# Last token group dense, two routed phases of three and two groups, 384-column logits

**Profile.** The page is one execution under the profiler, slowest core; times in us unless marked ns, Lnnn a source line. Parts: engine busy times, 40 slices in busy tenths (PEclk is TensorE's granted clock), DMA queues, the critical chain, the costliest instruction groups (busy, mean ns, idle before and its releaser), DMA issues.

```text
span 779.7 us, 13864 instructions
## 1 busy us (share of the span) xinstructions
PE 669.3 (86%) x4528; PEld 523.5 (67%) x4528; DVE 509.7 (65%) x1160; ACT 323.9 (42%) x604; POOL 277.3 (36%) x268
## 2 busy tenths in 40 slices
PE   5889995967899997499999999999999988999970
PEld 4569994967888887475444444444488987888860
DVE  7976767466555859837666666665967575556663
ACT  1234453211344443113676667666523212444430
POOL 0125652053704237153102543220280367006075
PEclk9999997567799999799999999999998799999995
DMA  8899100013556655055545456500400143457565
GB/s 316 296 341 339 53 0 1 0 69 108 174 178 204 202 163 152 26 152 103 93 76 108 97 97 121 79 21 17 196 11 1 44 147 128 130 164 236 159 202 188
DMA packets 60695, 101.24 MB, mean 130 GB/s; under 512 B 10732, under 2 KB 51212, under 8 KB 59864
## 3 DMA queue, kind: packets, MB, share of 16 engines
q1 hardware_dynamic: 48920, 78.86, 34.4%
q0 software_dynamic: 6912, 18.88, 7.6%
q10 hardware_dynamic: 4800, 2.66, 2.0%
HBM read 65.75 MB, written 49.80 MB: 148 GB/s over the span
## 4 chain that ended last, share of the span: by engine, by line
PE 65%; DVE 21%; issue 6%; DMA 3%; ACT 2%; POOL 1%; SPq 0%; POOLq 0%; DVEq 0%; ACTq 0%
PE PS L1588 10%; PE PS L1590 8%; PE PS L1589 8%; PE PS L1941 8%; PE PS L1916 5%; PE PS L1925 5%; PE PS L1837 3%; PE PS L1949 3%; PE PS L2032 2%; PE PS L1722 2%; DVE stats L1077 2%; PE PS L1758 2%; PE PS L1737 2%; DVE MX L1501 2%; PE PS L1735 1%
## 5 line engine op out<-in xcount | busy, mean ns | idle before, releaser
L1501 DVE TENSOR_REDUCE MX<-PS 128x2 f32<-128x576 f32 x144 | 108.6, 756 | 61.1 <-PE PS L1925 60.1
L885 ACT ACTIVATE PR<-PS 96x768 f32<-96x768 f32 x144 | 115.9, 807 | 56.1 <-PE PS L1916 55.5
L611 POOL DMA_INDIRECT gb<-results,posI x72 | 73.6, 1023 | 135.0 <-DMA results<-yb 114.5
L602 POOL DMA_INDIRECT slots<-xaug,posI x72 | 71.6, 994 | 98.6 <-DVEq L1265 77.9
L1941 PE MATMUL PS<-PR,VA 128*32 128x288 f32 x768 | 66.9, 423 | 0.6 <-ACT yr L919 0.6
L1925 PE MATMUL PS<-KS,QS 48*128 48x288 f32 x288 | 54.3, 373 | 7.6 <-DVE MX L1501 6.0
L1916 PE MATMUL PS<-QS,KS 50*96 50x384 f32 x288 | 59.7, 412 | 1.0 <-DMA QS<-scrM 0.6
L1398 DVE TENSOR_TENSOR xsl<-PS,xsh 128x512 fp32r<-128x512 f32 x58 | 40.0, 691 | 29.0 <-ACT xsh L788 28.6
L628 POOL TENSOR_TENSOR ql<-qf,qh 128x288 fp32r<-128x288 f32 x24 | 19.1, 800 | 108.5 <-ACT qh L856 108.3
L1916 PEld LDWEIGHTS PS<-QS,KS 50*96 50x96 f32 x288 | 23.2, 157 | 49.0 <-ACT PR L885 24.8
L794 ACT ACTIVATE sgr<-PS 128x256 f32<-128x256 f32 x58 | 22.4, 386 | 80.8 <-PE PS L1590 80.8
(11 more groups left out here) (310 smaller groups left out, 1869.2 us busy)
## 6 DMA issues: line engine op xcount, KB each, us to landing
xg<-slots SPq DMA_DIRECT2D x58, 256.0 KB, 3.5
results<-yb SPq DMA_DIRECT2D x58, 256.0 KB, 2.3
slots<-in_pads SPq DMA_DIRECT2D x2, 3712.0 KB, 25.2
results<-in_pads SPq DMA_DIRECT2D x2, 3712.0 KB, 35.4
QS<-scrH SPq DMA_DIRECT2D x28, 144.0 KB, 4.5
W1raw<-in_w SPq DMA_DIRECT2D x2, 1920.0 KB, 9.6
W0raw<-in_w SPq DMA_DIRECT2D x1, 3456.0 KB, 12.2
scrH<-qh SPq DMA_DIRECT2D x8, 432.0 KB, 2.5
```

Of the source, the lines that this page charges most:

```text
L602: pool.indirect_dma_start(slots[:, :], row_at(ap=posI[:, c, j:j + 1], axis=0), xaug[:, j, :], None, bounds_check=NTILE * P - 1, oob_is_err ...
L611: pool.indirect_dma_start(gb[L][:, j % NGB, c, :], None, results[:, :], row_at(ap=posI[:, c, j:j + 1], axis=0), bounds_check=NTILE * P - 1 ...
L885: A_(PR[0:KT, ca:cb + 1:cb - ca, :], PS[0:KT, b:b + 2, 0:CW], ACT.Exp).then_inc(s["e_exp"], 1)
L1501: V.tensor_reduce(MX[:, hf, z:z + NSH // 2 + 1:NSH // 2], PS[:, b:b + 2, 0:POS], AX_X, ALU.max).then_inc(s["e_mx"], 1)
```

**Timings so far.**

- time, median of 3: 786.66 us (783.21 to 786.96)
- the profiled execution, its time / its span: 781.46 / 779.7 us
- TensorE (PE) busy: 669.3 us, 86%
- VectorE (DVE) busy: 509.7 us, 65%
- ScalarE (ACT) busy: 323.9 us, 42%
- GpSimd (POOL) busy: 277.3 us, 36%
- granted clock of TensorE, mean: 0.922
- one scatter / one gather on GpSimd, of 72 each: 994 / 1023 ns, with 300 ns between two
- chain that ended last: PE 65%, DVE 21%, issue 6%, DMA 3%

**Task.**

```python
# layer 0
scores = sigmoid(x @ router_weight.T)
# the better of two groups of four experts, and in it the top 2
topk_w = topk_w / (topk_w.sum(-1) + 1e-20)
comb = (one_hot(topk_idx, E) * topk_w[..., None]).sum(1)
y = einsum('tei,eih->teh', silu(g) * u, w_down)
return einsum('teh,te->th', y, comb) + shared
# layer 1
topw, topi = top_k(sigmoid(xf @ gate_w.T + lb_bias), 2)
for e in range(E):
    m = topi == e
    wmean = (topw * m).sum() / maximum(m.sum(), 1)
    out = out + where(m.any(-1)[:, None], mlp(xf, e) * wmean, 0)
out = out + shared
```

**Change tried.** The logits come out transposed, experts as partitions and 384 tokens as columns, are copied by ScalarE to SBUF and turned back by three small transposes. The counts that come ahead of a tile are formed on VectorE by shifted additions (`run0`, `run1`), so that a ranking is two matmuls. The routed phases have 3 and 2 groups, 25 and 19 expert tiles, 22 pairs. The last group goes through all 8 experts (`gate_up_all`, `down_all`), its outputs weighted by `dw` (zero where an expert isn't chosen) and added to `h` from PSUM. Fillers (`fill`, matmuls whose results nobody reads) stand ahead of and in the logits of layer 0 and ahead of its first pair.

```diff
-PHG = (2, 3, 1)
+PHG = (3, 2)
-NPAIR = (sum(PTL) + 1) // 2
+NPAIR = sum(PTL) // 2
-COMBINE = [15, 16, 17, 18, 19, 20, 27, 28, 29, 30] + [NPAIR + 2] * 8
+COMBINE = list(range(18, 27)) + [NPAIR + 7, NPAIR + 8, NPAIR + 9] + [NPAIR + NE + LAG] * (NSP - 12)
+WARM_R = 24
@@ VectorE, select
+            own(V.tensor_tensor(run0[:, RPAD:RPAD + nj, :], sel[:, a:a + nj, :], sel[:, a - 1:a + nj - 1, :], ALU.add))
+            src, dst = run0, run1
+            for k in (2, 4, 8):
+                if k < nj:
+                    own.settle()
+                    own(V.tensor_tensor(dst[:, RPAD:RPAD + nj, :], src[:, RPAD:RPAD + nj, :], src[:, RPAD - k:RPAD - k + nj, :], ALU.add))
+                    src, dst = dst, src
@@ VectorE, chosen_experts
+            def accumulate_all(n):
+                b = 4 + 2 * (n % 2)
+                dve.wait_ge(s["u_dn"], G + n + 1)
+                dve.wait_ge(s["u_acc"], G + n)
+                for t in range(GT):
+                    hj = h[:, DG * GT + t, :]
+                    ins = V.scalar_tensor_tensor(out=hj, in0=PS[:, b + t // 2, (t % 2) * D:(t % 2) * D + D], scalar=dw[:, t, n:n + 1], in1=hj, op0=ALU.mult, op1=ALU.add)
+                ins.then_inc(s["u_acc"], 1)
@@ TensorE, the logits of a group
-                for k in range(KC):
-                    M(all_, xTh[:, k, z], rwx[L][:, k, :], start=(k == 0), stop=False)
-                for k in range(KC):
-                    ins = M(high, xTl[:, k, z], rwx[L][:, k, 0:NE], start=False, stop=(k == KC - 1))
+            split3(PS[0:NE, bank, 0:GW], [(rwh[L][:, k], rwl[L][:, k], xTh[:, k, ds(g * GW, GW)], xTl[:, k, ds(g * GW, GW)]) for k in range(KC)])\
+                .then_inc(s["f_lg"], 1)
@@ TensorE, router_back
+                ins = nc.tensor.transpose(PS[:, bank, c:c + NE], lgT[:, b, t * P:t * P + P], ident[0:NE, 0:NE])
+        def fill(n, bank):
+            for _ in range(n):
+                M(PS[:, bank, 0:GW], W_h[0][:, 0:P], W_h[0][:, P:P + GW], start=True, stop=True)
@@ TensorE, rank
-                M(r, lt[:, :], sel[:, a:a + n + 1, :], start=True, stop=False)
-                for j in range(n):
-                    M(r[:, j + 1:n + 1, :], ones[:, :], sel[:, a + j:a + j + 1, :].broadcast_to([P, n - j, NE]), start=False, stop=(j == n - 1))
+            rows = (run1 if NJ[ph] <= 4 or NJ[ph] > 8 else run0)[:, RPAD + NJ[ph] - 1, :]
+            M(r[:, 0:NE], lt[:, :], rows, start=True, stop=True)
+            return M(r[:, NE:2 * NE], ones[:, :], rows, start=True, stop=True)
@@ TensorE, chosen_experts
+            def gate_up_all(n):
+                wait(pe, s["u_mul"], U + n - 1)
+                xs = [(xTh[:, c, DG * GW:TOK], xTl[:, c, DG * GW:TOK]) for c in range(KC)]
+                for u in range(2):
+                    Wh, Wl = w_part(W_h[L], L, u), w_part(W_l[L], L, u)
+                    ins = split3(PS[:, 2 * u + n % 2, 0:GW], [(Wh[:, n, c], Wl[:, n, c], *xs[c]) for c in range(KC)])
+                ins.then_inc(s["u_gu"], 1)
+            def down_all(n):
+                pe.wait_ge(s["u_al"], U + n + 1)
...
+                for t in range(GT):
+                    c = slice(t * P, t * P + P)
+                    ins = split3(PS[:, 4 + 2 * (n % 2) + t // 2, (t % 2) * D:(t % 2) * D + D], [(ahd[:, n % 2, c], ald[:, n % 2, c], Dh[:, n], Dl[:, n])])
+                ins.then_inc(s["u_dn"], 1)
...
             pe.wait_ge(s["u_mul"], UB[L] + HALVES[L] * NG)
+            if L == 0:
+                fill(WARM_R, 0)
             rows(0)
...
+                else:
+                    gate_up_all(i - NPAIR)
...
+            for n in range(2, NE + LAG):
+                if n < NE:
+                    gate_up_all(n)
+                down_all(n - LAG)
@@ TensorE, in order
-        prep(0, lambda g: 2 + g % 2 * 2)
         pe.wait_ge(s["w_split0"], NG)
+        fill(8, 7)
+        prep("c", 0)
```

More of the change, by code:

```diff
@@ L37 @@
 HALVES = (1, 2)
-UB = (0, NG * HALVES[0])
-GB = (0, NG)
-PHG = (2, 3, 1)
+UB = (0, NG + NE)
+GB = (0, NG + NE)
+PHG = (3, 2)
 NPH = len(PHG)
@@ L46 @@
 T0 = [sum(PTL[:n]) for n in range(NPH)]
-PARTS = ((0,), (1, 2))
+DG = sum(PHG)
+NSP = DG * GT
+SX = (1, NJ[0] + 2)
+SXD = SX[1] + NJ[1]
+RPAD = 8
 CUT = NJ[0]
-NPAIR = (sum(PTL) + 1) // 2
+NPAIR = sum(PTL) // 2
 NTILE = 2 * NPAIR
@@ L158, in build @@
     rw = [keep(f"rw{x}", [P, KC, NE]) for x in range(2)]
-    rwx = [keep(f"rwx{x}", [P, KC, 2 * NE], F32R) for x in range(2)]
+    rwh = [keep(f"rwh{x}", [P, KC, NE], F32R) for x in range(2)]
+    rwl = [keep(f"rwl{x}", [P, KC, NE], F32R) for x in range(2)]
     lt = keep("lt", [P, P])
@@ L284, in build @@
     sel = seq("sel", [P, NT + NPH, NE], cur=ak)
-    ranks = seq("ranks", [P, NT - CUT + len(PARTS[1]), NE], cur=ak)
+    run0 = seq("run0", [P, RPAD + KTMAX, NE], cur=ak)
+    run1 = seq("run1", [P, RPAD + KTMAX, NE], cur=ak)
+    ranks = seq("ranks", [P, 2 * NE], cur=ak)
+    dw = seq("dw", [P, GT, NE], cur=ak)
     more = seq("more", [P, NE, KTMAX], cur=ak)
@@ L324, in build @@
         assert max(wr[0], dense[0]) <= last_raw
+    xl_at = base0 + 4 * (NT * D + KC * TOK)
+    dk = [xl_at]
+    sgd = seq("sgd", [P, 2, GW], cur=dk)
+    aad = seq("aad", [P, 2, GW], cur=dk)
+    assert dk[0] <= xl_at + 4 * DG * GW
+    dk = [xl_at + 4 * TOK]
+    ahd = seq("ahd", [P, 2, GW], F32R, cur=dk)
+    ald = seq("ald", [P, 2, GW], F32R, cur=dk)
+    assert dk[0] <= xl_at + 4 * (TOK + DG * GW)
     def srt_part(n):
@@ L760, in high, with logits @@
             A_(xTh[:, :, ds(g * GW, GW)].rearrange("p k (t c) -> p t k c", t=GT), group_ps(bank).rearrange("p t (k c) -> p t k c", k=KC), ACT.Copy).then_inc(s["n_hi"], 1)
+        def logits(L, g):
+            act.wait_ge(s["f_lg"], L * NG + g + 1)
+            A_(lgT[:, g % 2], PS[0:NE, 6, 0:GW], ACT.Copy).then_inc(s["f_lgT"], 1)
         def sigmoid(L, part):
             z = (slice(0, CUT), slice(CUT, NT))[part]
-            act.wait_ge(s["f_raw"], 2 * L + part + 1)
-            A_(sc[:, z, :], sc[:, z, :], ACT.Sigmoid).then_inc(s["f_sig"], 1)
+            if L == 0:
+                act.wait_ge(s["f_lgt"], (PHG[0], NG)[part])
+                A_(sc[:, z, :], PS[:, 7, 0:NT * NE].rearrange("p (j e) -> p j e", e=NE)[:, z, :], ACT.Sigmoid).then_inc(s["f_sig"], 1)
+            else:
+                act.wait_ge(s["f_raw"], part + 1)
+                A_(sc[:, z, :], sc[:, z, :], ACT.Sigmoid).then_inc(s["f_sig"], 1)
         def shared_experts(L):
@@ L806, in result, with unit @@
                 A_(yb[L][:, q % NYR], PS[:, 6 + q % 2, :].rearrange("p (a d) -> p a d", a=2), ACT.Copy).then_inc(s[f"r_ye{q % 2}"], 1)
+            U, G = UB[L] + HALVES[L] * NG, GB[L] + NG
+            def unit(n):
+                act.wait_ge(s["u_gu"], U + n + 1)
+                A_(sgd[:, n % 2], PS[:, n % 2, 0:GW], ACT.Silu).then_inc(s["u_silu"], 1)
+                act.wait_ge(s["u_mul"], U + n + 1)
+                wait(act, s["u_dn"], G + n - 1)
+                A_(ahd[:, n % 2], aad[:, n % 2], ACT.Copy).then_inc(s["u_ah"], 1)
             row_high(0)
@@ L818, in chosen_experts @@
                     row_high(i + 2)
+                if i >= NPAIR:
+                    unit(i - NPAIR)
+            for n in range(2, NE):
+                unit(n)
         def prep(L, bank):
@@ L826, in prep @@
                     std(REST, GT)
+                if g:
+                    logits(L, g - 1)
                 if g == 3:
@@ L830, in prep @@
                     sigmoid(L, 0)
+            logits(L, NG - 1)
             sigmoid(L, 1)
@@ L1173, in low, with raw_scores @@
                             xTh[:, :, ds(g * GW, GW)].rearrange("p k (t c) -> p t k c", t=GT).bitcast(F32), ALU.subtract).then_inc(s["n_lo"], 1)
-        def raw_scores(L, part):
+        def raw_scores(part):
             z, n = ((slice(0, CUT), CUT), (slice(CUT, NT), NT - CUT))[part]
[L1178 to L1185, removed]
+            dve.wait_ge(s["f_lgt"], NG + (PHG[0], NG)[part])
+            V.tensor_tensor(sc[:, z, :], PS[:, 7, 0:NT * NE].rearrange("p (j e) -> p j e", e=NE)[:, z, :],
+                            lb1[:, :].unsqueeze(1).broadcast_to([P, n, NE]), ALU.add).then_inc(s["f_raw"], 1)
         def choose_groups(part):
@@ L1231, in select @@
             own.settle()
-            for ph in PARTS[part]:
-                ins = V.tensor_scalar(sel[:, J0[ph] + ph:J0[ph] + ph + NJ[ph], :], t1[:, J0[ph]:J0[ph] + NJ[ph], :], 1.5, None, ALU.is_lt)
-                ins.then_inc(s["f_sel"], 1)
+            own(V.tensor_scalar(sel[:, SX[part]:SX[part] + n, :], t1[:, z, :], 1.5, None, ALU.is_lt))
+            own.settle()
+            a, nj = SX[part], NJ[part]
+            own(V.tensor_tensor(run0[:, RPAD:RPAD + nj, :], sel[:, a:a + nj, :], sel[:, a - 1:a + nj - 1, :], ALU.add))
+            src, dst = run0, run1
+            for k in (2, 4, 8):
+                if k < nj:
+                    own.settle()
+                    own(V.tensor_tensor(dst[:, RPAD:RPAD + nj, :], src[:, RPAD:RPAD + nj, :], src[:, RPAD - k:RPAD - k + nj, :], ALU.add))
```

(127 more changed lines are left out.)

83 lines of the change are left out of this document (45 added, 38 removed).

**After the run.** Run time went down by 5.0%.

The changed kernel takes 746.52 us (median of 4, 742.27 to 749.61) against 785.68 us (783.21 to 786.96): the ratio is 0.9501, 95% interval 0.944 to 0.9563. Its profiled execution took 744.2 us and has a span of 742.4 us, 37.3 us less than before.

What follows compares the result with a forecast made beforehand. TensorE was taken to set the pace in both expert stages, except for ranking in the shared-expert stages and gathers at layer ends. Savings of 14 + 5 - 5 + 16 + 6 = 36 us gave 751 us, 8 times in 10 between 740 and 765.

Steps and rivals of the forecast that it cites:

- Ahead of the pairs of layer 0: Layer 0 before its first pair: 14 us saved by ranking, dropped third placement, fillers and wider logits, less about 2 for 24 fillers.
- Ahead of the pairs of layer 1: Layer 1 before its pairs, warmer at 0.92 and TensorE mostly busy: only the ranking itself goes, 5 us saved.
- The swap of seven pairs for eight units: Expert stages: seven fewer pairs give 23.2 us, eight dense units cost 25.6; 2.5 us lost per layer, 5 in all.
- The strongest rival: Dense units chained at 6 us each, 22 us more per layer, clock gives 7 less: about 795 us; slower had 0.02.
- The end: After layer 1's last pair: of 23 us with TensorE empty about 7 stay, 16 saved, as the dense group needs no gathers.
- The row preparation of layer 0: Layer 0's row preparation, 32 us with 21.11 of TensorE: gathers no longer pace it, 6 us saved.

**Why the prediction was right.**

Foretold were 751 us, a range of 740 to 765 and "faster" with 0.96; the kernel took 746.5 us against 785.7. That the total came so close is partly luck. Five terms made up the 36 us foretold; against the profiles they missed by 2.8 us too much (layer 0 ahead of its pairs), 6.6 too little (the same in layer 1), 2.2 too little (the swap of pairs for units), 2.5 too much (the end) and 5.4 too much (row preparation), and 3.2 us came in attention, which was no term.

**The main cause.** The largest part of the gain comes from two routed phases in place of three together with the dense last group: alone, with the old logits and ranking and no fillers, they took 758.6 us against 787.9 on the same chip, 29.3 us less. Most of this comes from the phases: two phases of three groups with nothing dense took 765.6 us against 789.5, 23.9 us less (17 by the ratio, 19.3 by the spans), as there are 25 pairs for 29 in each layer, one placement less, and shared stages 6.3 and 2.9 us shorter. Its end, though, is 33.4 us, 9.7 longer than before. The dense group mends that: from the last expert matmul to the last output 10.2 us, where the kernel before took 23.7, since the last group is added from PSUM and no row of it has to be stored, gathered and added. It costs 14.8 and 15.0 us of expert work for this and gets back 23.2 at the end and 6.3 behind layer 0, so that it is about even in the profiles, and 13 us ahead by the ratios (0.9614 against 0.9782); how much it adds to the smaller number of phases stays open between the two. The short ranking by shifted additions and the 384-column logits bring 17.7 us more, to 740.9. The fillers take back between 2.5 (spans of the profiled executions) and 9 us (ratios): without them the ratio is 0.9386 against 0.9501.

The chain of waits at the end of the kernel before shows what the last group had to go through, a store and then, behind the gathers, the last one's landing:

```profile
756.69 3.48 DMA results<-yb
...
772.12 2.81 DMA gb<-results,posI
```

**Ahead of the pairs of layer 0** (foretold 14 us saved: 10 by the ranking, 3 by the dropped third placement, 3 by fillers and logits, less 2 for the 24 fillers ahead of the first pair): the first pair starts at 189.5 us instead of 200.7, 11.2 saved. All its sizes were off, and the errors partly cancelled. The ranking matmuls shrank by 2.4 us at the first ranking and 5.1 at the second, but the shared-expert stage became only 5.1 us shorter by them (43.4 to 38.3 us; 1.9 us in the changed kernel against itself with the old ranking put back), and not 10. Fewer phases with the dense group gave 7.1 us of the stage and not 3. The wide logits gave 5.1 and the first 16 fillers 1.0, foretold together as 3 (the kernel these are counted from, with narrow logits and the new ranking, started its shared expert 1.7 us later than the one before it). And the 24 fillers cost 5.4 us and not 2: they were priced low because the scatters were thought to fill the stage, but the first rows were there when the last shared matmul ended.

**Ahead of the pairs of layer 1** (foretold 5 us, "only the ranking itself goes", since the clock was at 0.92 there): measured 11.6 us, 1.2 in the logits and 10.4 in the shared expert. This step failed, by two terms put at nothing. The first is the dropped third phase: two phases and the dense group alone shortened the shared expert by 4.7 us, of which TensorE's busy time is 1.1 (50.03 to 48.92 us) and its idle time the rest. The second is the clock. The mean of 0.92 hid a stretch at half clock: the kernel before, the end of layer 1's logits, then the first and second part of its shared expert,

```profile
597.10:603.60 6.50, 6.50 (x34) 6.50 (x34) 4.15 (x20) 1.06 (x3) 0.00 (x0) 0.51 0.00 0
603.60:614.40 10.80, 10.80 (x39) 10.80 (x40) 3.16 (x14) 2.55 (x4) 0.35 (x1) 0.50 0.01 2
614.40:660.40 46.00, 39.23 (x268) 37.83 (x267) 32.34 (x98) 11.74 (x25) 33.40 (x34) 1.00 0.36 121
```

The clock had fallen in the narrow logits: it was 1.00 up to 597.1 us. Half of those 10.8 us, 5.4, was the most to be had behind them, and with 384-column logits the whole stretch runs at 1.00. Ranking and logits share this gain, so each one's part depends on the other: with the narrow logits the new ranking shortens the shared expert by 5.1 us (clock 0.90 to 0.96) and the wide logits then by 0.7; with the wide logits in place and the clock at 1.00 the new ranking is worth 2.2 us, and the 3.5 ahead of it (52.1 to 48.6, clock 0.90 to 1.00) go to the clock. With the narrow logits put back into the changed kernel alone, the granted clock of layer 1's logits is 0.67, the stage is 4.3 us longer, and the kernel takes 753.9 us. At the low level, 1.2 GHz, a 384-column matmul starts 0.32 us after the last one (150.70 to 151.02 us in the trace before) and at the high level, 2.4 GHz, 0.174 us (the mean of twelve from 725.73 to 727.82 us in the trace after). The Trainium skill, in "TensorE: Matmul & The Clock Gate", section "Wait — 56ns, not 53.3ns?", gives N / 1.2 GHz from start to start while cold and N / 2.4 GHz plus about 2.5 ns once warm. The estimate from that page for 384 columns is 320 and 163 ns; the trace agrees with the first and lies 11 ns above the second.

**The swap of seven pairs for eight units** (2.5 us more per layer): 0.9 and 1.9 us more. A unit, one expert's pass over the dense group, takes 3.14 us (foretold 3.2) and a pair of expert tiles 3.31. The strongest rival, units chained at 6 us each, did not come: TensorE issues two units' gate and up matmuls ahead of a unit's down matmuls, and starts the next unit 3.14 us after the last. (The 795 us given for this rival leave out one of its own terms: 44 us more for the units and 7 for the clock make 802.)

**The end** (16 us saved, 7 to stay): 13.5 saved, 10.2 stay. VectorE at the end of layer 1 of the kernel after, timeline, and the output's queue:

```profile
733.74 1.26 DVE L1493 SCALAR_TENSOR_TENSOR h<-PS,dw,h 128x256 f32<-128x256 f32 x3
...
735.94 3.56 SPq L571 DMA_DIRECT2D out_tokens<-h  x3
...
738.18 0.48 DVE L1439 SCALAR_TENSOR_TENSOR h<-gb,wgt,h 128x256 f32<-128x256 f32 x1
```

The gathers did fit under the units, if only just: the last twelve, two for each of the second phase's six tiles and not six as foretold, run from 714.6 to 731.7 us, and the last matmul ends at 732.2. What stays is VectorE, which ends its weighted additions 6.5 us after the last matmul (738.66 - 732.2), and then the output.

**The row preparation of layer 0** (6 us saved, "gathers no longer pace it"): 34.6 us became 34.0. This step failed too. The gathers are gone from it, but two other waits came in. VectorE still has additions of the last units to make, and the first transposes start 7.8 us after the last expert matmul where it was 5.2 before. Then 22 filler matmuls stand between the first groups. The first two lines are VectorE's and TensorE's timeline, the last two the chain of waits of the kernel after, start and us:

```profile
298.98 1.05 DVE L1135 TENSOR_SCALAR xn<-h,mv,rstd 128x256 f32<-128x256 f32 x3
...
303.44 0.82 PE L1823 MATMUL PS<-ident,xn 128*128 128x128 f32 x6
...
298.50 5.10 PE PS L1873 x22
303.60 0.67 PE PS L1823 x6
```

The change left these fillers as they were. In the kernel before they ran beside VectorE's additions of gathered rows; with those gone they are on the path themselves. The next group was ready at 300.03 us and its transposes start at 303.44, so they hold it up by up to 3.4 us; no run leaves them out. The same stage with the same instructions took 31.8 us at a clock of 0.84 in the kernel with the dense group alone, so part of the miss is the clock (0.75 here). The 3.2 us in attention (254.3 to 251.1 us from its first projection to layer 1) go with the clock as well: no edit touches that stage, and over the kernels it took 251.1 us at 1.00 to 255.8 us at 0.97.

**What to carry to other kernels.**

Fillers that keep a clock up have to be priced against the wait they stand in, and again after every change that shortens that wait: here 24 lengthened a stage by 5.4 us, and 22 others hold up to 3.4 us of the path once the work beside them was gone. Read the clock in stretches of a few microseconds: a stage's mean of 0.91 hid 10.8 us at half speed. Trading routed work for dense work that needs no gather pays where the gather has nothing to hide behind, at the end (8.2 us here), and loses in the middle of a kernel (8.5 us). And split a change that does two things: two phases instead of three gave most of the gain by themselves.

**What the runs showed of the hardware.**

TensorE can be busy nearly all the time and still be granted the low clock. In layer 1's logits, twelve matmuls of 16 and 8 columns per group kept it busy 18.50 of 19.60 us at 0.67, and six of 384 columns 12.69 of 15.30 us at 1.00, with the same large transposes between and three small ones more per group. And the time of one kernel's executions can go with the clock that each gets: the changed kernel with the old ranking took 748.72 us at a mean clock of 0.967 and 755.31 to 758.11 us at 0.951 to 0.958.
